# A three-layer message-passing network with a relational network behind it: features loaded in pieces, first tables without staging copies, staggered split

### Which function is being tuned?

```python
for l in range(3):                       # first network
    m = relu(concat([x[dst], x[src], edge_attr], 1) @ msg_w[l] + msg_b[l])
    agg = segment_sum(m, dst, n)
    x = relu(concat([x, agg], 1) @ upd_w[l] + upd_b[l])
# x = layernorm(x_in + x)
for r in range(2):                       # second network
    W = einsum('rb,bio->rio', coef[r], bases[r])
    hproj = einsum('ni,rio->rno', h, W)
    h = segment_sum(hproj[etype, src], dst, n) + h @ wself[r] + bias[r]
# out = layernorm(x + h)
```

### Which lines change?

The features (`xT`) are loaded in four pieces with a semaphore each; layer 0's message weights and the first indices are issued by ScalarE, those of layers 1 and 2 go among the late loads. The first tables are unrolled over seven groups: TensorE reads `xaT` (whose row of ones is set by a memset on VectorE) instead of `stage_T`, and writes six PSUM banks in turn; the middle piece of `a3` is made by VectorE instead of ScalarE. `place_i` lies in `b3` instead of `agg`, `agg` is zeroed by GpSimd ahead of the gathers, `rel_sb` and the load of `xres` move to the start of layer 2. The row store and the places come earlier in their queues. The split is staggered: each step takes the first piece of the next group and the last one of this.

```diff
@@ -66,9 +66,10 @@
...
     NORM_STEPS = 13
-    LATE = 2 + LAYERS + 4 * RLAYERS
-    LOADED = 16 * 4
-    FIRST_LOADED = 16 * (1 + 3 * LAYERS)
+    PIECES = -(-NG // 2)
+    LATE = 2 + LAYERS + 4 * RLAYERS + 3 * (LAYERS - 1)
+    LOADED = 16 * 2
+    FIRST_LOADED = 16 * 3
     ds = bass.ds
...
@@ -158,7 +159,7 @@
...
 
-        place_i = agg[0:PAIRS, :, :].rearrange("p w d -> p (w d)")[:, 0:CHUNK].bitcast(I16)
+        place_i = b3[0:PAIRS, :, :, :].rearrange("p k w d -> p (k w d)")[:, 0:2 * CHUNK].bitcast(I16)
 
...
@@ -193,6 +194,8 @@
...
                  for s, (a, b) in enumerate(HALF)]
+        first_ps = [bank[:, :].rearrange("p (w d) -> p w d", d=2 * D)
+                    for bank in (step_ps[0], step_ps[1], pre[0], pre[1], found, sums)]
         rel_ps = [T_ps[0], T_ps[1], pre[0][:, :]]
...
...
@@ -237,7 +241,9 @@
...
 
-        xT_staged = sem("xT_staged")
+        xT_loaded = [sem(f"xT_loaded{k}") for k in range(PIECES)]
+        chunk_loaded = sem("chunk_loaded")
+        last_loaded = sem("last_loaded")
         ab_done = sem("ab_done")
...
@@ -365,15 +371,13 @@
...
 
-            sp.dma_start(xaT[0:D, :], xT).then_inc(first_loaded, 16)
-            for l in range(LAYERS):
-                sp.dma_start(w_ij_all[0:D, l, 0:D], msg_w[l, 0:D, :]).then_inc(first_loaded, 16)
-                sp.dma_start(w_ij_all[0:D, l, D:], msg_w[l, D:2 * D, :]).then_inc(first_loaded, 16)
-                sp.dma_start(w_ij_all[D:D + 1, l, 0:D], msg_b[l:l + 1, :]).then_inc(first_loaded, 16)
-            sp.dma_start(chunk_dst[:, :, :], dst_rows.rearrange("(p a) e -> p a e", a=2)).then_inc(loaded, 16)
+            for k in range(PIECES):
+                part_of = slice(2 * k * GN, min(2 * (k + 1) * GN, NP))
+                sp.dma_start(xaT[0:D, part_of], xT[:, part_of]).then_inc(xT_loaded[k], 16)
+            sp.dma_start(chunk_dst[:, :, :], dst_rows.rearrange("(p a) e -> p a e", a=2)).then_inc(chunk_loaded, 16)
+            sp.dma_start(src_last, src_rows.rearrange("(p a) e -> p (a e)", a=2)).then_inc(last_loaded, 16)
+            sp.dma_start(src_sb[:, :], src).then_inc(loaded, 16)
             sp.dma_start(dst_sb[:, :], dst).then_inc(loaded, 16)
-            sp.dma_start(src_sb[:, :], src).then_inc(loaded, 16)
-            sp.dma_start(src_last, src_rows.rearrange("(p a) e -> p (a e)", a=2)).then_inc(loaded, 16)
             sp.wait_ge(const_pool, 1)
...
@@ -382,6 +386,10 @@
...
             late += [(b_upd_all[:, l:l + 1], upd_b[l, :].unsqueeze(1)) for l in range(LAYERS)]
+            for l in range(1, LAYERS):
+                late += [(w_ij_all[0:D, l, 0:D], msg_w[l, 0:D, :]),
+                         (w_ij_all[0:D, l, D:], msg_w[l, D:2 * D, :]),
+                         (w_ij_all[D:D + 1, l, 0:D], msg_b[l:l + 1, :])]
             for r, (ba, co, ws, bi) in enumerate([(bases1, coef1, wself1, bias1),
...
@@ -440,8 +448,6 @@
...
 
-            for b in range(BUFFERS):
-                load_indices(M, b, b, src)
             for q in range(2):
...
@@ -449,11 +455,11 @@
...
             sp.dma_start(base_dram.rearrange("(p a) -> p a", a=2), window_base[:, :]).then_inc(range_stored, 16)
+            sp.wait_ge(rows_made, 2)
+            sp.dma_start(row_dram.rearrange("(p a) e -> p (a e)", a=2), row_f).then_inc(rows_stored, 16)
             sp.wait_ge(range_stored, 32)
...
             sp.dma_start(base_bc[:, :], base_dram.unsqueeze(0).to_broadcast([P, NCH])).then_inc(range_loaded, 16)
-            sp.wait_ge(rows_made, 2)
-            sp.dma_start(row_dram.rearrange("(p a) e -> p (a e)", a=2), row_f).then_inc(rows_stored, 16)
             sp.wait_ge(rows_stored, 16)
...
@@ -464,8 +470,6 @@
...
             load_row(2, 2, 0)
-            sp.wait_ge(rel_rows_made, 1)
-            sp.dma_start(xres[:, :, :], x_rows.rearrange("(w p) d -> p w d", p=P)).then_inc(x_loaded, 16)
             with sp.Fori(0, LAYERS - 1) as l:
...
@@ -490,6 +494,7 @@
...
             pool.iota(lo_id[:, :], [[CANDIDATES * P, STEPS_HI]], base=0, channel_multiplier=1).then_inc(const_pool, 1)
+            pool.memset(agg[:, :, :], 0.0).then_inc(agg_zeroed, 1)
 
...
@@ -597,9 +602,28 @@
...
 
-            with act.Fori(0, NG) as j:
-                msg_tables(None, j, j)
-            act.wait_ge(first_loaded, FIRST_LOADED)
+            def first_tables(j):
+
+                for s, (a, b) in enumerate(HALF):
+                    u = 2 * j + s
+                    act.wait_ge(ab_done, u + 1)
+                    act.activation(b_rows[:, j * GROUP + a:j * GROUP + b, :], first_ps[u % len(first_ps)][:, 0:b - a, D:],
+                                   ACT.Copy).then_inc(b_copied, 1)
+                    act.activation(a3[:, j * GROUP + a:j * GROUP + b, 0:D], first_ps[u % len(first_ps)][:, 0:b - a, 0:D],
+                                   ACT.Copy).then_inc(a_hi, 1)
+                act.wait_ge(b_copied, 2 * j + 4)
+                act.dma_start(msg_table[0][j * GN:(j + 1) * GN, :].rearrange("(w p) d -> p w d", p=P),
+                              b_rows[:, j * GROUP:(j + 1) * GROUP, :]).then_inc(msg_stored, 16)
+
+            act.dma_start(w_ij_all[0:D, 0, 0:D], msg_w[0, 0:D, :]).then_inc(first_loaded, 16)
+            act.dma_start(w_ij_all[0:D, 0, D:], msg_w[0, D:2 * D, :]).then_inc(first_loaded, 16)
+            act.dma_start(w_ij_all[D:D + 1, 0, 0:D], msg_b[0:1, :]).then_inc(first_loaded, 16)
+            for b in range(BUFFERS):
+                act.dma_start(idx[b][:, :], src[:, b * TILES:(b + 1) * TILES]).then_inc(M["idx_loaded"][b], 16)
+            act.wait_ge(const_pool, 11)
+            act.activation(col_ps[:, 0:P], col_id[:, :], ACT.Copy).then_inc(setup_act, 1)
+            for j in range(NG):
+                first_tables(j)
             act.wait_ge(late_loaded, 16 * LATE)
...
@@ -648,11 +672,22 @@
...
                 act.wait_ge(found_done, NCH * l + 1)
-                with act.Fori(0, NG) as j:
-                    group = b_rows[:, ds(j * GROUP, GROUP), :]
-                    act.activation(b3[:, 0, ds(j * GROUP, GROUP), :], group, ACT.Copy).then_inc(split_hi, 1)
+                act.wait_ge(places_stored, 16)
+
+                def take_hi(j):
+                    act.activation(b3[:, 0, ds(j * GROUP, GROUP), :], b_rows[:, ds(j * GROUP, GROUP), :],
+                                   ACT.Copy).then_inc(split_hi, 1)
+
+                def take_mid(j):
                     act.wait_ge(split_rest, NG * l + j + 1)
-                    act.activation(b3[:, 1, ds(j * GROUP, GROUP), :], group, ACT.Copy).then_inc(split_mid, 1)
+                    act.activation(b3[:, 1, ds(j * GROUP, GROUP), :], b_rows[:, ds(j * GROUP, GROUP), :],
+                                   ACT.Copy).then_inc(split_mid, 1)
+
+                take_hi(0)
+                with act.Fori(0, NG - 1) as j:
+                    take_hi(j + 1)
+                    take_mid(j)
+                take_mid(NG - 1)
 
...
@@ -662,6 +697,8 @@
...
             set_weights(LAYERS - 1)
+            act.wait_ge(rel_rows_made, 1)
+            act.dma_start(xres[:, :, :], x_rows.rearrange("(w p) d -> p w d", p=P)).then_inc(x_loaded, 16)
             pipeline(act, LAYERS - 1, msg_ahead, msg_cycle,
...
@@ -769,11 +806,9 @@
...
 
-            def msg_tables(t, weights, staged=None):
+            def msg_tables(t, weights):
 
                 for s, (a, b) in enumerate(HALF):
-                    if staged is not None:
-                        pe.wait_ge(staged, 2 * t + s + 1)
                     pe.wait_ge(b_copied, 2 * t + s + 1)
...
@@ -856,8 +891,19 @@
...
             pe.wait_ge(const_pool, 11)
-            with pe.Fori(0, NG) as j:
-                msg_tables(j, w_ij_all[:, 0, :], staged=xT_staged)
+            pe.wait_ge(first_loaded, FIRST_LOADED)
+            for j in range(NG):
+                pe.wait_ge(xT_loaded[j // 2], 16)
+                for s, (a, b) in enumerate(HALF):
+                    u = 2 * j + s
+                    if u >= len(first_ps):
+                        pe.wait_ge(b_copied, u - len(first_ps) + 3)
+                        pe.wait_ge(a_rested, u - len(first_ps) + 3)
+                    for w in range(a, b):
+                        last = nc.tensor.matmul(first_ps[u % len(first_ps)][:, w - a, :],
+                                                xaT[0:D + 1, (j * GROUP + w) * P:(j * GROUP + w + 1) * P],
+                                                w_ij_all[:, 0, :], start=True, stop=True)
+                    last.then_inc(ab_done, 1)
             pe.wait_ge(b_copied, 2 * NG + 2)
...
@@ -899,10 +945,11 @@
...
 
+            nc.vector.memset(xaT[D:D + 1, :], 1.0)
             nc.vector.memset(stage_T[D:D + 1, :], 1.0)
...
             dve.wait_ge(const_pool, 11)
-            nc.vector.tensor_copy(col_ps[:, 0:P], col_id[:, :])
+            dve.wait_ge(setup_act, 1)
             nc.vector.tensor_copy(col_ps[:, P:], lo_id[:, :])
...
@@ -996,12 +1043,10 @@
...
 
-            def split_tables(t, j, between=None):
+            def split_tables(t, j):
 
...
```

(73 more changed lines are left out.)

### What did one profiled run look like?

How to read it: one execution, slowest core, us unless ns; L and a number is a source line. 1 busy time by engine, 2 the same in 40 slices (tenths; PEclk the granted TensorE clock), 3 DMA queues, 4 the chain that set the end, 5 groups by cost and what they waited for, 6 DMA issues and landing times.

```text
span 9311.8 us, 175661 instructions
## 1 busy us (share of the span) xinstructions
PE 5651.2 (61%) x52500; PEld 4681.0 (50%) x52501; DVE 4884.5 (52%) x7675; ACT 2826.0 (30%) x3338; POOL 6851.8 (74%) x7245
## 2 busy tenths in 40 slices
PE   6888888789888888888888823332233222222222
PEld 5777777677777776666677622222222222222222
DVE  6777777677777677666677622222222232233332
ACT  3443444444444443344444311111111111111111
POOL 5777777677777776777777577777777677777776
PEclk9999999999999999999999955555555555555555
DMA  4333333233333332333333211111111111111111
GB/s 93 74 72 73 72 72 73 66 74 72 73 72 73 72 73 66 76 76 76 77 75 74 71 28 35 35 35 27 35 35 35 32 28 27 28 28 28 28 28 26
DMA packets 672261, 514.45 MB, mean 55 GB/s; under 512 B 315327, under 2 KB 468004, under 8 KB 671974
## 3 DMA queue, kind: packets, MB, share of 16 engines
q0 software_dynamic: 231360, 237.38, 13.6%
q1 hardware_dynamic: 401128, 243.21, 10.4%
q10 hardware_dynamic: 39648, 32.12, 1.0%
HBM read 477.83 MB, written 32.62 MB: 55 GB/s over the span
## 4 chain that ended last, share of the span: by engine, by line
POOL 52%; issue 21%; PE 20%; DVE 3%; DVEq 1%; ACT 1%; DMA 1%; POOLq 1%; ACTq 0%; SPq 0%
POOL gath L499 52%; PE found L729 11%; PE pre L739 2%; PE pre L712 2%; PE sums L720 2%; DVEq L360 1%; PE x_sums L720 1%; PE step_ps L839 1%; PE step_ps L781 0%; DMA gath<-msg_table,idx 0%; DVE mask L916 0%; DVE picked L923 0%; DVE hot L936 0%; PE step_ps L799 0%; PE step_ps L788 0%
## 5 line engine op out<-in xcount | busy, mean ns | idle before, releaser
L499 POOL DMA_INDIRECT gath<-msg_table,idx x4104 | 3897.0, 950 | 1407.5 <-issue 1309.4
L499 POOL DMA_INDIRECT gath<-rel_table,idx x3126 | 2952.0, 944 | 1032.8 <-issue 1031.3
L720 PE MATMUL sums<-m,hot 128*128 128x128 f32 x7840 | 1426.7, 340 | 2014.3 <-DVE m L1220 2006.3
L729 PEld LDWEIGHTS found<-b,mask 128*128 128x128 bf16 x22932 | 2232.8, 99 | 814.3 <-issue 534.1
L729 PE MATMUL found<-b,mask 128*128 128x256 bf16 (+1 forms) x22932 | 2532.9, 271 | 124.6 <-DVE picked L923 124.4
L720 PEld LDWEIGHTS sums<-m,hot 128*128 128x128 f32 x7840 | 1299.4, 251 | 2074.6 <-DVE m L1220 2030.2
L936 DVE TENSOR_TENSOR hot<-col_ps,dst_rel 128x1024 fp32r<-128x1024 f32 x980 | 1194.4, 1219 | 794.3 <-PE sums L720 772.0
L1220 DVE TENSOR_TENSOR m<-pre,m 128x512 fp32r<-128x512 f32 x392 | 270.9, 691 | 1641.6 <-ACT m L679 1641.1
L916 DVE TENSOR_TENSOR mask<-col_ps,row 128x1664 bf16<-128x1664 f32 x590 | 1109.3, 1880 | 0.0
L549 ACT ACTIVATE apart<-place,minus_place 128x1024 bf16<-128x1024 int16 x588 | 675.3, 1148 | 994.3 <-DMA place<-place_dram 844.2
L739 PE MATMUL pre<-w_e_diag,attr 128*128 (+1 forms) x1176 | 717.8, 695 | 419.9 <-issue 383.4
(11 more groups left out here) (120 smaller groups left out, 3166.9 us busy)
## 6 DMA issues: line engine op xcount, KB each, us to landing
place<-place_dram SPq DMA_DIRECT2D x588, 256.0 KB
gath<-msg_table,idx POOLq DMA_INDIRECT x4104
gath<-rel_table,idx POOLq DMA_INDIRECT x3126, 2.4
row<-row_dram SPq DMA_DIRECT2D x590, 64.0 KB
attr<-in_edge_attr SPq DMA_DIRECT2D x588, 64.0 KB
rel_table<-rel_buffer ACTq DMA_DIRECT2D x98, 256.0 KB
idx<-in_src SPq DMA_DIRECT2D x588, 4.0 KB
idx<-rel_sb SPq DMA_DIRECT2D x392, 4.0 KB
```

The costliest lines, as they stand in the source:

```text
L499: pool.indirect_dma_start(gath[:, b * TILES + u, :], None, table, bass.IndirectOffsetOnAxis(ap=idx[b][:, u:u + 1], axis=0)).then_inc(S["ga ...
L720: last = nc.tensor.matmul(to[:, 0:2 * D], hots[:, u, :], parts[:, u, :], start=u == 0, stop=u == TILES - 1)
L729: last = nc.tensor.matmul(found[:, 0:wins * D], mask[q][:, i, :], b3[:, k, CANDIDATES * i:CANDIDATES * i + wins, :].rearrange("p w d -> p ...
```

### What were the times without the change?

| stretch (us of the span) | what |
|---|---|
| 0 to 50 | loads, first tables |
| 50 to 91 | ranges, places, masks, zeroing, split |
| 53.18 to 1777 | GpSimd's gathers of layer 0 |
| 1799 to 5316 | layers 1 and 2 |
| 5316 to 9311.8 | second network |

### What happened to the run time?

About level: a run takes 0.23% less time than it did.

The new kernel takes 9291.29 us (median, 9288.61 to 9294.33), the kernel before 9312.34 us in the same comparison: ratio 0.9977, 95% interval 0.9969 to 0.9986, 21 us less. The profiled execution has a span of 9292.5 us, 19.3 less than before.

The account below looks back on a forecast made before the run. The prediction took GpSimd's start and slow gathers to bound layer 0 (24 us), and TensorE's chain layer 2. Its terms 17 + 4.8 + 2.6 + 2 = 26 us gave 9311 - 26 = 9285 us, range 9277 to 9297.

Parts of the forecast that it names:

- first miss: Split in layers 0 and 1: staggering saves some 4.5 us for seven groups, but GpSimd's pace hides this there.
- The start: First tables, layer 0: PE begins near 11, not 14 us; six banks, smaller loads: groups 21, not 35 us; 17 gained.
- Gathers slowed by VectorE: Layer 0: VectorE no longer zeroes agg or makes rel_sb beside GpSimd's gathers, together 4.8 us gained.
- The wait for the main loop: Layer 0: GpSimd's 2.63 us wait goes, since the main loop also starts over 20 us earlier.
- Second miss: Layer 2, chain through TensorE: staggered split saves some 4.5 us, less 1.8 for rel_sb, 2 us gained.
- the way to the slower side: Late unrolled code, clashing memset and zeroing, xres delaying layer 2 loads: start gains 5, layer 2 loses 10; 9316 us; slower 0.02.

### Why was the prediction right, and where it was not?

The forecast was 9285 us in a range of 9277 to 9297; measured were 9291.3, so 21 us were gained and not 26. The direction and the gain up to the end of layer 0 came as forecast; two steps of the prediction did not hold, and in a third the size held and its reason did not.

**The main cause.** The gain is GpSimd's earlier first gather. Before, it waited until 53.18 us for the stores of the first tables; now it starts at 35.77, 17.4 us earlier, and layer 1 starts 24.7 us earlier. With the gathers of the new kernel held back by 10.0 us, and TensorE's loop not delayed, layer 1 started 6.6 us later and the kernel took 9300.1 us. Of the other 3.4 us of that delay, 2.9 came back because the gathers then met fewer of VectorE's operations. It takes the earlier start of TensorE's loop too (65.64 instead of 91.23 us), as the first miss shows.

**The start: forecast 17 us, measured 17.4.** TensorE starts 3.7 us earlier (forecast near 11 us, measured 10.44; as forecast, VectorE's memset of the row of ones, 5.29 us long, is what holds the start up, with VectorE's setup behind it), the time from there to the last store is 12.7 us shorter, and 1.0 lies between the last store and the first gather. A group takes 2.99 us, as forecast (3.0), but the prediction gave six PSUM banks as the reason. With two banks and all else new a group takes 3.41 us and the first gather comes at 38.32: the banks are worth 0.4 us a group. The other 1.6 agree with what stood on the chain of the old loop's turn and is gone: ScalarE's table load, 1.28 us in each of seven turns, and the last staging copy, 0.34 us. That the total fitted while its main reason was another is luck. In the new trace there is one such load, at 5.42 us, ahead of the tables, at a copy which ScalarE now makes before them. The Trainium skill, "ScalarE activation tables: per-element evaluation and per-set limits", section "Table sets in the compiler and the runtime", says that table loads are placed per block of code; the trace agrees as far as it goes, as ScalarE's first operation was in the body of the loop before and stands ahead of it now, and the later loop of the split, copies only, has no load in its turns (0 in 7). Whether unrolling was needed for this, or the earlier copy is enough, was not tested.

**Gathers slowed by VectorE: forecast 4.8 us, measured 5.2.** What the gathers take above 0.945 us each sums to 10.4 us before and 5.2 after. With the zeroing of agg put back on VectorE the gather beside it took 4.05 us instead of 0.94; with rel_sb made in the preparation again, the one beside it took 2.15. The Trainium skill, "SBUF — State Buffer", section "SBUF: two separate sides", says that VectorE and GpSimd share a pair of ports which one instruction holds whole, on VectorE's side one in a two-port mode or with two inputs in SBUF. The trace agrees for rel_sb, which has two such inputs, and for the masks, of which one input is in PSUM: the gathers beside them took 0.94 and 0.95 us. The memset has no input and slows its gather most (the gather ended 1.3 us behind the end of the 2.67 us memset); whether it runs in such a mode, no run shows.

**The wait for the main loop: forecast 2.6 us, measured 2.0.** GpSimd's wait after its first 28 gathers, with all four buffers full, went from 2.63 to 0.67 us.

**First miss: the staggered split was to be hidden in layers 0 and 1.** It is not, in layer 0 at the least. It shortens the split there by 5.9 us (14.8 to 8.9, forecast 4.5). With the split of before put back in the new kernel, TensorE's loop starts 6.7 us later, GpSimd stops for 6.17 us with its four buffers full, layer 1 starts 8.0 us later, and the kernel takes 9302.3 us. The prediction counted the loop's earlier start as given, and overlooked that this start hangs on the split: once the gathers begin 17 us earlier, the loop has to begin that much earlier too, or GpSimd waits for it. Of the gain, the split is a necessary part. In layer 1 the sign is the same and the size is open: it takes 1733.2 to 1734.0 us in the five profiles with the staggered split (before: 1736.5), and 1734.7 to 1737.1 in the three with the old one, the longest of these from an execution 10.4 us above its median.

**Second miss: layer 2 was to gain 2 us, and lost 8.5** (1833.4 us instead of 1824.9). The gain that was counted came: the split is 5.6 us shorter there (14.4 to 8.8), and TensorE's loop starts 5.9 us closer to the layer's first gather. But from there on 14.4 us were lost, for which the forecast had only 1.8 for rel_sb (its 4.5 for the split less 1.8 was put at 2). Two causes were found, and they leave a part open. 3.6 us are the load of xres and the making of rel_sb, which now stand at the layer's start: with both put back in the preparation it took 1829.8 us; but that cost 1.0 us in layer 0, and the time did not change within its interval (9292.8 us, ratio 0.9977 like the new kernel). The other is TensorE's longer code, which the prediction left at nothing in this layer. The kernel before, with nothing changed but 42 unrolled matmuls in a stretch where TensorE waits, took 7.4 us more for layer 2 (1832.3 us) and 9319.3 us in all, against 9312.9 (ratio 1.0007, interval 0.9997 to 1.0017, so the total alone does not prove it). If both count in full in the new kernel, 3.4 of the 14.4 us stay open; in that kernel ScalarE's and VectorE's code also changed, and this was not parted.

How the longer code costs time is seen in part. The six pauses of TensorE after each group's third step sum to 38.7 us with it instead of 34.7; in the new kernel they sum to 38.9. Before, the five long ones held two packets of the instruction queue each and lasted 5.95 to 6.60 us. With the longer code three of the five, and in the new kernel two, held three packets, and these lasted 7.2 to 8.1 us. Behind such a pause TensorE starts at its low level (granted clock 0.50, 1.2 GHz, in the rows at 4139.5 us before and 4117.4 in the new kernel), and the 39 `found` matmuls that follow take 4.85 to 5.98 us instead of 4.18 at 1.00 (2.4 GHz); over the five they sum to 27.8 us in both kernels with longer code and 26.7 before, so that is about 1 us more. Together this names 5 of the 7.4 us. The Trainium skill, "Runtime: NRT & Kernel Launch", section "Instruction fetch mechanics", says that code is fetched in blocks of 16 KiB and that a branch out of the blocks at hand has to wait for a fetch. The extra packet agrees with that; that it is the position of the step's code against such a block, and not the length as such, was not tested.

So the sum by stages is: forecast 24 us up to the end of layer 0, nothing in layer 1 and 2 in layer 2; measured, in the profiled executions, 24.7, 2.7, -8.5, and 0.5 in the second network, 19.3 in all. That the time lies in the range although layer 2 went the other way by 10.5 us is owed to the width of the range and to the 2.7 us of layer 1, which nothing in the prediction foresaw. What the prediction named as the way to the slower side, xres loaded in layer 2 at a price of 10 us, exists, at no more than 3.6 us with rel_sb in it.

### What carries over to other kernels?

Where one engine feeds the rest through a few buffers, its first instruction and the consumer's first have to move together: gathers begun 17 us earlier were worth it in full only because the consumer's loop began 26 us earlier. Look for table loads inside a short loop before giving the credit to buffers. Unrolling one-time code can be paid for thousands of us later, in pauses of the same engine while its instructions are fetched; compare each stage's length in the two traces, also of the stages that the change leaves alone, and split a stage's balance into its gain and its loss before looking for causes.

### What did the runs show of the hardware?

- 42 matmuls on TensorE that delayed the next loop by 0.4 us made a later stage 7.4 us longer (1824.9 to 1832.3 us), in part through longer pauses of TensorE behind each group's third step (34.7 to 38.7 us in six of them). Pauses with two packets of the instruction queue lasted 5.95 to 6.92 us in the kernel before, the same with longer code, and the new kernel, and those with three 7.19 to 8.13; over all runs the two kinds just overlap (up to 7.11, and from 6.66).
- A 2.67 us memset on VectorE stretched the gather beside it on GpSimd from 0.94 to 4.05 us, and one operation of 1.79 us on integers (rel_sb) from 0.94 to 2.15; two masks, 3.69 us together with one input in PSUM, left the gathers beside them at 0.94 and 0.95. A memset of the same size on GpSimd took 2.70 us and met no gather.
- In one loop of the kernel before, whose body held ScalarE's first operation, ScalarE loaded its table in each of seven turns, 1.28 us each; in a later loop of seven turns with nothing but copies it loaded none.
- The records show a granted clock of 1.00 over the first tables, but their 14 matmul passes took 3.33 us there and 1.80 us at the end of layer 0, also at 1.00. Which of the two levels TensorE had in the preparation can't be told from the record alone; the durations are nearer the low one.
